# Inner layer's and gate's bias moved into the weights' column sums, membership matrices kept in a table

## The diff under test

The normalized rows of the expert part carry a constant: `nbb` gets `LN_UP` added, so that `XN` holds (x_hat + 1) times 1024. Every column of the scaled `W1` and `Wg` gets the total bias divided by 512 added to each element, and the bias product is taken with `ln_b - ln_g`. Since x_hat sums to zero over a row, the product then holds the bias by itself. The four bias matmuls of `up`, the tiles `b1s` and `c2row`, the function `bias1_parts`, and the addition in `logits` go. `one_hot` writes into a table of 79 membership matrices (in `raw` and `sq`), in pass 1 alone; passes 2 and 3 read it. The buffers of pass 3 that lay in `raw` and `sq` (`OUT`, `FH`, `HS`, `GEL`, the late turned rows) move into weight tiles that are no longer used and into the ring of `X2`.

```diff
@@ -67,7 +67,7 @@
 GEL_RING = 8
 
 Y_LN, Y_H = 2.0 ** 8, 2.0 ** 13
-ROOT_D = 22.63
+ROOT_2D = 32.0
 
 
 class Tile:
@@ -330,8 +330,6 @@
         G = [sb(f"G{i}", [P, 2 * D], F16) for i in range(2)]
         G += [area[:, 22 * D + D * i:23 * D + D * i].bitcast(F16) for i in range(GRING - 2)]
 
-        Sm = [sb(f"Sm{i}", [P, P], F16) for i in range(GRING)]
-
         Sl = [sb(f"Sl{i}", [P, D]) for i in range(2)]
         X = [sb(f"X{i}", [P, D]) for i in range(2)]
         R = [sb(f"R{i}", [P, D]) for i in range(2)]
@@ -348,9 +346,6 @@
         scl = sb("scl", [P, X_RING])
         st6 = sb("st6", [P, 6])
         mv = sb("mv", [P, X_RING, 2])
-        c2row = sb("c2row", [P, P], F16)
-        b1s = sb("b1s", [P, D], F16)
-        b1h = sq[0:2, 3, 0:D // 2].bitcast(F16)
 
 
         psA = [ps(f"psA{i}", [P, D]) for i in range(2)]
@@ -409,6 +404,13 @@
         smat = view(P * 28, T, NP_)
         iu = view(P * 29, T, 2 * T)
 
+        sm_rows = raw.rearrange("p a c n -> p (a c n)").bitcast(F16)
+        sm_more = sq.rearrange("p c n -> p (c n)").bitcast(F16)
+
+        def members(t):
+            k = t.t
+            return sm_rows[:, P * k:P * (k + 1)] if k < 64 else sm_more[:, P * (k - 64):P * (k - 63)]
+
         NB = 0
         nI = view(NB, NP_, 2 * NF).rearrange("p (k two) -> p k two", two=2)
         nZ, nCZ, nR, nSL, nDG = (view(NB + P * (2 + i), NP_, NF) for i in range(5))
@@ -449,11 +451,11 @@
         XN = ring(16 * D, 2)
         GEL = ring(18 * D, 2)
         Z = ring(20 * D, 2)
-        rawf = raw.rearrange("p a c n -> p (a c n)")
-        OUT = [rawf[:, D * i:D * (i + 1)] for i in range(2)]
-        FH = [rawf[:, D * (2 + i):D * (3 + i)].bitcast(F16).rearrange("p (a n) -> p a n", a=2) for i in range(2)]
-        HS = [rawf[:, D * (4 + i):D * (5 + i)] for i in range(2)]
-        GEL += [sq[:, i, :] for i in range(4)] + [rawf[:, D * i:D * (i + 1)] for i in (6, 7)]
+        old = {n: WT[n].rearrange("p a c n -> p (a c n)").bitcast(F32) for n in ("n2", "s1", "s2")}
+        OUT = [old["s2"][:, D * i:D * (i + 1)] for i in range(2)]
+        FH = [old["s2"][:, D * (2 + i):D * (3 + i)].bitcast(F16).rearrange("p (a n) -> p a n", a=2) for i in range(2)]
+        HS = [old["s1"][:, D * i:D * (i + 1)] for i in range(2)]
+        GEL += [old["s1"][:, D * i:D * (i + 1)] for i in (2, 3)] + [old["n2"][:, D * i:D * (i + 1)] for i in range(4)]
 
 
         HTR = []
@@ -467,10 +469,7 @@
             return words.bitcast(F16).rearrange("p (a c n) -> p a c n", a=2, c=KC)
 
         HT_LATE = [as_turned(area[:, 8 * D + D * i:8 * D + D * (i + 1)]) for i in range(max(LATE[0], LATE[1]))]
-        spare = WT["s1"].rearrange("p a c n -> p (a c n)").bitcast(F32)
-        HT_LAST = [as_turned(spare[:, D * i:D * (i + 1)]) for i in range(4)]
-        HT_LAST += [as_turned(sq[:, i, :]) for i in range(4)]
-        HT_LAST += [as_turned(rawf[:, D * i:D * (i + 1)]) for i in (6, 7)]
+        HT_LAST = [as_turned(X2[X2_RING - LATE[2] + i]) for i in range(LATE[2])]
 
         def turned_rows(t, l):
             k = late_place(t, l)
@@ -1077,10 +1076,6 @@
             def scales(c, k):
 
                 dve.wait_ge(s_nrm, k)
-                if c == C["w1"]:
-
-                    link(dve.tensor_reduce(small[:, 2:3], b1b[:, :], AX.X, ALU.max, apply_absolute_value=True))
-                    link(dve.tensor_scalar(nrm[:, c:c + 1], small[:, 2:3], 1.0 / 32, nrm[:, c:c + 1], ALU.mult, ALU.max))
                 bits = nrm[:, c:c + 1].bitcast(U32)
                 link(dve.tensor_scalar(expo[:, :], bits, 0x7F800000, None, ALU.bitwise_and))
                 link(dve.tensor_scalar(downs[:, c:c + 1], expo[:, :].bitcast(F32), 0.5 / WUP, None, ALU.mult))
@@ -1143,6 +1138,7 @@
             def bias_columns():
 
                 dve.wait_ge(s_bload, 16 * 15)
+                link(dve.tensor_tensor(bcol[:, :], bcol[:, :], gcol[:, :], ALU.subtract))
                 for c in range(KC):
                     link(dve.tensor_scalar(bmat[:, c, :], ones[:, :], bcol[:, c:c + 1], None, ALU.mult))
                 dve.tensor_scalar(small[:, 0:1], ones[:, 0:1], 1.0, None, ALU.mult).then_inc(s_bm, 1)
@@ -1172,14 +1168,16 @@
                 dve.wait_ge(s_wload[m % 2], 64 * (m // 2 + 1))
                 dve.wait_ge(s_ffb, 2)
                 link(dve.tensor_tensor(b1b[:, :], psA[1][:, :], b1b[:, :], ALU.add))
-                link(dve.tensor_copy(bgb[:, :], psA[0][:, 0:EXPERTS]))
+                link(dve.tensor_scalar(b1b[:, :], b1b[:, :], 1.0 / D, None, ALU.mult))
+                link(dve.tensor_scalar(bgb[:, :], psA[0][:, 0:EXPERTS], 1.0 / D, None, ALU.mult))
                 for c in range(KC):
-                    link(dve.tensor_scalar(w[:, c, :], w[:, c, :], gcol[:, c:c + 1], None, ALU.mult))
+                    link(dve.scalar_tensor_tensor(w[:, c, :], w[:, c, :], gcol[:, c:c + 1], b1b[:, :], ALU.mult, ALU.add))
                 dve.tensor_scalar(small[:, 0:1], ones[:, 0:1], 1.0, None, ALU.mult).then_inc(s_wgain, 1)
 
             def gate_gain():
                 for c in range(KC):
-                    link(dve.tensor_scalar(wgs[:, c, :], wgr[:, c, :], gcol[:, c:c + 1], None, ALU.mult))
+                    link(dve.scalar_tensor_tensor(wgs[:, c, :], wgr[:, c, :], gcol[:, c:c + 1], bgb[:, :],
+                                                  ALU.mult, ALU.add))
                 dve.tensor_scalar(small[:, 0:1], ones[:, 0:1], 1.0, None, ALU.mult).then_inc(s_wgain, 1)
 
             def gate_norm():
@@ -1195,23 +1193,12 @@
                                               wg16[:, :, 0:EXPERTS], ALU.mult, ALU.subtract))
 
                 c1 = C["w1"]
-                link(dve.tensor_scalar(small[:, 3:4], nrm[:, c1:c1 + 1], ROOT_D, small[:, 2:3], ALU.mult, ALU.add))
+                link(dve.tensor_scalar(small[:, 3:4], nrm[:, c1:c1 + 1], ROOT_2D, None, ALU.mult))
                 link(dve.tensor_scalar(small[:, 3:4], small[:, 3:4], 1.0, None, ALU.max))
                 link(dve.tensor_scalar(expo[:, :], small[:, 3:4].bitcast(U32), 0x7F800000, None, ALU.bitwise_and))
                 link(dve.tensor_scalar(downs[:, CB:CB + 1], expo[:, :].bitcast(F32), 0.5 / FF_UP, None, ALU.mult))
                 link(dve.tensor_scalar(ups[:, CB:CB + 1].bitcast(U32), expo[:, :], 0x7F800000, None, ALU.bitwise_xor))
                 link(dve.tensor_scalar(ups[:, CB:CB + 1], ups[:, CB:CB + 1], FF_UP, None, ALU.mult))
-
-            def bias1_parts():
-
-                c1 = C["w1"]
-                link(dve.memset(c2row[:, :], CARRY))
-                link(dve.memset(b1s[:, :], 0.0))
-                link(dve.tensor_scalar(sq[0:2, 0, :], b1b[0:2, :], ups[0:2, c1:c1 + 1], LN_UP / CARRY, ALU.mult, ALU.mult))
-                link(dve.tensor_copy(b1h, sq[0:2, 0, :]))
-                link(dve.tensor_tensor(sq[0:2, 1, :], sq[0:2, 0, :], b1h, ALU.subtract))
-                link(dve.tensor_scalar(sq[0:2, 2, :], b1h, iden[0:2, 0:1], None, ALU.mult))
-                link(dve.scalar_tensor_tensor(b1s[0:2, :], sq[0:2, 1, :], iden[0:2, 1:2], sq[0:2, 2, :], ALU.mult, ALU.add))
 
             def last_scales():
                 c1, c2 = C["w1"], C["w2"]
@@ -1393,7 +1380,7 @@
                      + [(WSTEP(C["w1"]) - 1, gain, None), (WSTEP(C["w1"]), gate_gain, None),
                         (STEP_GATE + 2, gate_norm, None),
                         (STEP_GATE + 3, gate_parts, None),
-                        (STEP_GATE + 5, bias1_parts, None), (STEP_GATE + 7, last_scales, None),
+                        (STEP_GATE + 7, last_scales, None),
                         (STEP_GATE + 9, bias2_parts, None),
                         (STEP_SLOTS - 2, unplaced_nodes, None),
                         (STEP_SLOTS, node_ranks, None), (STEP_SLOTS + FREE_STEPS, slots_by_node, None),
@@ -1404,11 +1391,8 @@
 
             def one_hot(t, l):
 
-                s = ph[l]
-                i = t.slot(GRING)
-                after(dve, s.agg, (t + (1 - GRING)).n)
-                dve.tensor_scalar(Sm[i][:, :], iota16[:, :], colT[:, t.t:t.t + 1], rowval[:, 0:1],
-                                  ALU.is_equal, ALU.mult).then_inc(s.smat, 1)
+                dve.tensor_scalar(members(t), iota16[:, :], colT[:, t.t:t.t + 1], rowval[:, 0:1],
+                                  ALU.is_equal, ALU.mult).then_inc(ph[l].smat, 1)
 
             def carry_lo(t, l):
                 s = ph[l]
@@ -1460,7 +1444,8 @@
                     sev(late_tile(k, l - 1), l - 1)
 
                 late_steps = [(-3 if l == 1 or k < LATE[1] - 1 else 0, sev_late, k) for k in range(LATE[l - 1])]
-                run_plan(T, [(5, lambda t, l=l: one_hot(t, l)), (1, lambda t, l=l: turn(t, l)),
+                built = [(5, lambda t, l=l: one_hot(t, l))] if l == 1 else []
+                run_plan(T, built + [(1, lambda t, l=l: turn(t, l)),
                                       (2, lambda t, l=l: hlo(t, l)), (0, lambda t, l=l: ylo(t, l)), (3, lambda t, l=l: carry_lo(t, l)),
```

(21 more changed lines are left out.)

## What the kernel has to compute

```python
def reference(x, ...):
    x = x + gnn(layernorm(x))
    x = x + ffn(layernorm(x))
    return x

def gnn(h):                          # three layers
    for l in range(3):
        h_neigh = segment_sum(h[src], dst) / max(deg, 1)
        r = relu(h @ W_self[l] + h_neigh @ W_neigh[l] + b[l])
        h = r / max(norm(r), 1e-12)
    return h

def ffn(x):                          # 8 experts, hidden 64 each, the best two taken
    xn = layernorm(x) * ln_g + ln_b
    logits = xn @ Wg                                    # 512 x 8
    top_p, top_i = top_k(softmax(logits), 2); conf = top_p / sum(top_p)
    h = gelu(einsum('bsd,edh->bseh', xn, W1) + b1)      # 512 x (8*64)
    o = einsum('bseh,ehd->bsed', h, W2) + b2
    return layernorm(x + sum_k conf_k * o[top_i_k]) * out_g + out_b
```

## Baseline

| | before |
|---|---|
| median of 3 runs | 2141.41 us (2140.08 to 2141.87) |
| profiled execution, own time | 2143.21 us |
| its span in the trace | 2141.1 us |
| mean granted TensorE clock | 0.983 of full |
| PE busy | 2019.5 us (94%) |
| DVE busy | 1708.2 us (80%) |
| POOL busy | 1270.3 us (59%) |
| ACT busy | 1015.4 us (47%) |

### Profiler output for the unedited kernel

One profiled execution on the slowest core, in us unless ns is written; L12 is line 12 of the kernel. 1 busy time (PEld: TensorE's weight loads), 2 busy tenths in 40 slices (PEclk: granted clock), 3 DMA queues, 4 the chain that ended last, 5 costly groups with the idle time before them and its releaser, 6 DMA issues.

```text
span 2141.1 us, 44044 instructions
## 1 busy us (share of the span) xinstructions
PE 2019.5 (94%) x15231; PEld 1136.2 (53%) x15237; DVE 1708.2 (80%) x4183; ACT 1015.4 (47%) x1794; POOL 1270.3 (59%) x1396
## 2 busy tenths in 40 slices
PE   6999899997999999997999999997699999999996
PEld 3444444443444444443444444443477777777774
DVE  7678986555888888885888888875689999999985
ACT  4454333333443344443343334444677777677751
POOL 2884117684556566553444444443678888888865
PEclk9999999998999999999999999999899999999999
DMA  6664349963555555554666666664768989989973
GB/s 206 167 173 130 119 139 137 141 125 118 173 175 172 177 173 173 174 174 137 209 219 216 221 218 214 217 217 152 212 157 175 186 174 173 179 175 185 170 105 48
DMA packets 246210, 364.12 MB, mean 170 GB/s; under 512 B 115577, under 2 KB 115751, under 8 KB 245991
## 3 DMA queue, kind: packets, MB, share of 16 engines
q1 hardware_dynamic: 185175, 195.88, 35.4%
q0 software_dynamic: 60816, 165.43, 29.7%
HBM read 175.81 MB, written 165.31 MB: 159 GB/s over the span
## 4 chain that ended last, share of the span: by engine, by line
PE 56%; POOL 22%; issue 9%; DVE 5%; ACT 3%; DMA 3%; SPq 0%; POOLq 0%; DVEq 0%; ACTq 0%
PE psS L525 23%; PE psY L525 23%; POOL out_dram L863 4%; PE psT L1728 4%; POOL node_info L698 4%; POOL X L791 3%; POOL zr L854 2%; PE psY L1824 2%; POOL G L775 2%; POOL area L775 2%; DMA y_rows<-YB 2%; PE psA L1783 1%; PE psA L1782 1%; POOL scl L844 1%; POOL w_n L834 1%
## 5 line engine op out<-in xcount | busy, mean ns | idle before, releaser
L525 PE MATMUL psY<-w_n,HT 128*128 128x512 f16 x2664 | 617.9, 382 | 11.5 <-ACT HT L928 9.6
L525 PE MATMUL psS<-w_s,HT 128*128 128x512 f16 x2664 | 611.2, 379 | 1.0 <-DVE SB L1322 1.0
L525 PEld LDWEIGHTS psY<-w_n,HT 128*128 128x128 f16 x2664 | 261.1, 98 | 331.8 <-ACT HT L928 14.4
L525 PEld LDWEIGHTS psS<-w_s,HT 128*128 128x128 f16 x2664 | 251.5, 98 | 263.8 <-DVE SB L1322 1.2
L955 ACT ACTIVATE RR<-R 128x512 f32<-128x512 f32 x237 | 149.5, 631 | 304.4 <-DVE R L1431 302.5
L807 POOL DMA_INDIRECT y_rows<-YB,poutT x158 | 161.4, 1021 | 190.1 <-DVE YB L1310 158.0
L1322 DVE SCALAR_TENSOR_TENSOR SB<-psS,downs,bias 128x512 f32<-128x512 f32 x237 | 177.7, 750 | 70.0 <-PE psS L525 68.2
L800 POOL TENSOR_TENSOR scl<-ssm,halfpow 128x1 f32<-128x1 f32 x158 | 88.6, 561 | 238.9 <-DVE ssm L1449 238.9
L525 PE MATMUL psS<-w_w,raw 128*128 128x512 f16 x948 | 217.5, 379 | 0.8 <-ACT raw L1045 0.8
L1310 DVE SCALAR_TENSOR_TENSOR YB<-psY,YB 128x512 f16<-128x512 f32 x237 | 162.5, 686 | 51.9 <-ACT YB L921 51.7
L963 ACT ACTIVATE HH<-RR,scl 128x512 f16<-128x512 f32 x158 | 114.0, 722 | 150.1 <-POOL scl L800 150.1
(11 more groups left out here) (323 smaller groups left out, 3801.6 us busy)
## 6 DMA issues: line engine op xcount, KB each, us to landing
self_rows<-SB SPq DMA_DIRECT2D x236, 256.0 KB, 2.0
Sl<-self_rows SPq DMA_DIRECT2D x158, 256.0 KB
area<-in_x_dram SPq DMA_DIRECT2D x78, 256.0 KB, 5.0
y_rows<-YB SPq DMA_DIRECT2D x78, 256.0 KB
out_dram<-obb SPq DMA_DIRECT2D x78, 256.0 KB, 4.2
raw<-in_L_gnn_W_neigh_dram SPq DMA_DIRECT2D x12, 256.0 KB
raw<-in_L_gnn_W_self_dram SPq DMA_DIRECT2D x12, 256.0 KB, 4.0
y_rows<-YB,poutT POOLq DMA_INDIRECT x158, 3.0
```

The source lines that it names most:

```text
L525: mm = eng.matmul(acc, lhs[:, a, c, :], w[:, bpart, c, :], start=(c == 0 and n == 0), stop=(stop and c == KC - 1 and n == 2))
```

## A guess before measuring

The prediction took GpSimd to set the pace in pass 3, with TensorE and DVE just behind, and TensorE in passes 1 and 2. It summed 0.5 + 8 + 1 to about 9 us less: 2132 us, range 2119 to 2142.

## Timing with the edit

Change in run time: -0.35%.

| | before | after |
|---|---|---|
| median | 2141.59 us (2138.16 to 2146.72, 8 runs) | 2133.39 us (2130.77 to 2136.59, 8 runs) |
| ratio after/before | | 0.9965, 95% interval 0.9956 to 0.9974 |
| span of the profiled execution | 2141.1 us | 2131.9 us |

The account below looks back on a forecast made before the run.

Parts of the forecast that it names:

- pass 0 stood in it with 0.5 us: Pass 0: losing a few small DVE instructions was counted as under 1 us, entered in the sum as 0.5 us.
- pass 3 stood with 8 us: Pass 3, where the change was said to act: 8 us of the sum, from TensorE's saved matmul time.
- third term: The last figure of the sum 0.5 + 8 + 1: 1 us, with no place in the kernel stated.
- a few small: Pass 0: the DVE instructions that the change removes there, counted as under 1 us.
- Passes 1 and 2 were forecast to give nothing: Passes 1 and 2: the chain runs through TensorE's matmuls alone, so removing DVE's `one_hot` from pass 2 is worth almost nothing.
- GpSimd sets the pace: Pass 3: GpSimd waits for no engine and makes up nearly the whole chain, with TensorE and DVE just behind.
- a third to a half: Pass 3: the share of TensorE's 18 us expected to shorten the kernel, entered as 8 us.
- TensorE's 18 us: Pass 3: four 128-column matmuls fewer a tile, 0.22 us each tile, over 79 tiles 18 us.
- The price of one matmul: Pass 3: eight 128-column TensorE matmuls take 0.45 us in a row, so four fewer save 0.22 us a tile.
- less contention with DVE for GpSimd: Pass 3: one of two sources of the counted part of the 18 us, with no size of its own.
- the last steps: Near the end of pass 3: GpSimd has no more gathers and TensorE leads; second source, with no size of its own.
- DVE's 0.30 us a tile: Pass 3: DVE loses the 0.30 us of `one_hot` and gains one small instruction for each four tiles.

## Review

### Why the time fell by 7.5 us, and where the prediction was right by luck

The forecast was 2132 us, and 2133.39 us was measured; before it was 2141.59 us. The total came out right, but two terms of its sum were wrong in opposite directions: pass 0 stood in it with 0.5 us and gave 4.1, pass 3 stood with 8 us and its matmuls gave 2.4. That the sum fits is luck. Its third term, 1 us, had no row and no account behind it, and no run shows it.

**The main cause of the gain lies in pass 0, and the forecast had put it at under 1 us: wrong.** The function that split the inner bias into f16 parts ran seven small DVE instructions in a row, each waiting for the last, from 215.2 to 218.76 us, at a point where DVE, filled up with the slot tables, was the engine that everything waited for. With that work alone put back into the new kernel, unread, the ratio to the kernel before went from 0.9965 to 0.9984: 4.1 of the 7.5 us. In the traces it takes 37.6 to 37.7 us from tile 28 to tile 34 of pass 0 with these instructions and 34.3 us without them, four traces each. The forecast counted these instructions as "a few small" ones and gave no row of the stretch where they stand. The chain of waits from 214 to 220 us of the kernel before shows them one after the other.

**Passes 1 and 2 were forecast to give nothing: right.** From the first gather of pass 1 (5.7 us ahead) to the end of pass 2 (5.5 us ahead) nothing was gained. `one_hot` computed again, unread, in passes 2 and 3 left the ratio at 0.9965.

**In pass 3, that GpSimd sets the pace was read rightly.** It waited for no engine ahead of its gathers and its output DMA, and its own instructions and issue gaps filled the chain. Without the four bias matmuls a tile, and with nothing else changed, the pace, from one output DMA to the next, stayed at 7.458 us a tile against 7.459 us; with two small GpSimd instructions taken out, it fell to 7.286 us, and GpSimd then waited for DVE. Busy shares would have named the wrong engine. From 1640 to 1940 us of the kernel before (PE, PEld, DVE, ACT, POOL busy and instructions, then clock, DMA share, GB/s):

```profile
1640.00:1940.00 300.00, 290.35 (x3695) 216.51 (x3693) 286.54 (x823) 211.36 (x452) 259.64 (x292) 1.00 0.90 177
```

DVE is busy 96% and TensorE 97% here and GpSimd 87%, yet GpSimd is the one that sets the pace. The Trainium skill, Perfetto Trace Analysis, Identifying the Most-Contended Engine, takes the occupancy of VectorE, ScalarE and GpSimd as the measure of which engine binds; in this stretch the measurement decides otherwise, since GpSimd's issue gaps, 0.3 us ahead of each gather and 0.18 us ahead of the output's DMA, count as idle and are no slack. Together they are 32.4 us of these 300 us, and with them GpSimd is taken up for 97%. DVE, at 96%, had room: it waited for GpSimd's scale (`scl`) ahead of its residual sum, here from 1640 to 2060 us (us in total, times, longest):

```profile
DVE area L1480 <- POOL scl L844: 6.4, 13, 0.5
```

**What the change is worth in pass 3 was over-sized: the forecast took 8 us, a third to a half of TensorE's 18 us.** Leaving out the bias matmuls alone gave 2.4 us (ratio 0.9989, 0.9978 to 0.9999). Of this 1.9 us lies in the last 14 tiles, where GpSimd has no gathers left and TensorE leads (more than half of the chain from 2060 us on is its own). The price of one matmul was right: eight of 128 columns take 0.45 us, 0.056 us each. By the Trainium skill, TensorE: Matmul & The Clock Gate, "Wait — 56ns, not 53.3ns?", one of 128 columns takes 55.6 ns at the full clock; the trace agrees. What failed was the share of it that could reach the end. The forecast gave two reasons for "a third to a half", neither with a number. The first, less contention with DVE for GpSimd, doesn't show: the output's indirect DMA took 1.90 us on average in both kernels from 1640 us to 1940 us (1900 and 1907 ns), and GpSimd was busy 259.64 and 259.35 us of the 300. The second, the last steps, is where the gain is: as long as GpSimd set the pace, the share was nil (7.459 and 7.458 us a tile), and behind it the tiles came 6.52 us apart in place of 6.74.

**DVE's 0.30 us a tile were mis-read too.** The duration of `one_hot` overlaps the next instruction, which starts after 0.21 us, and `one_hot` had filled a wait between the search for the largest logits and the search for their places. Its removal gave 0.09 us between the two searches (0.29 to 0.20 us) and 0.07 us a tile by the mean of the whole piece, and the added bias instruction took 0.05 us a tile back. With `one_hot` put back into passes 2 and 3 of the new kernel, unread, the ratio was the new kernel's own, 0.9965. In the new kernel the stretch from 1640 to 1940 us reads:

```profile
1640.00:1940.00 300.00, 284.50 (x3553) 208.99 (x3551) 283.85 (x800) 213.35 (x458) 259.35 (x293) 1.00 0.93 179
```

DVE's busy time over 300 us fell by 2.7 us, about 0.07 us for each of 40 tiles, with the added bias instruction in it. The small net saving is also why taking the two instructions from GpSimd did not raise the worth of the change: with them gone DVE led, at 7.286 us a tile before and 7.275 us after. With a DVE instruction that depends on neither search put between them, the new kernel without the two GpSimd instructions fell by 21 us more, from 2124.13 to 2102.91 us, and TensorE led, at 6.93 us a tile.

Of the 7.5 us, the bias work on DVE accounts for 4.1 us and the matmuls for 2.4 us, each measured alone, each with an interval of 2 to 3 us to either side. The 1 us that is left is smaller than that, and isn't settled. The two single profiles differ by 9.2 us, more than the 7.5: starts wander from trace to trace, at tile 28 of pass 0 by up to 2.6 us in kernels with the same code up to there, and from late in pass 2 to the eighth tile of pass 3 by up to 2.8 us. Distances within a stretch wander less. By them the change is worth 3.3 us from tile 28 to 34 of pass 0, 5.5 us from tile 28 to the end of that pass (means of four traces with the seven instructions and four without), 1.0 us over 48 tiles of pass 3, and 2.6 us over its last 14 (75.5 and 72.9 us; 73.6 us with only the matmuls gone). Where the last 0.7 us of these 2.6 come from was not tried alone.

### What to carry to other kernels

Look at each place where a change removes an instruction, also the one-time ones: in a setup stage that interleaves with tiles, a chain of seven small instructions, once, on the engine that leads was worth more here than 316 matmuls on an engine that mostly didn't (4.1 and 2.4 us). Find the leading engine by who waits for nobody, counting its issue gaps as work, and give an engine behind it no share of its saving while the leader stands. And count a removed instruction by the distance from its start to the next one's, with and without it: if it stood between a producer and its consumer, part of the wait comes back in its place. The same goes for one that is added: put behind its producer, it cost 0.20 us here, though the next one starts 0.08 us behind it.

### What the runs showed of the hardware

- A DVE instruction that reads the result of a small one just ahead of it, with a semaphore between them, starts 0.20 us behind it (MAX8 to its reader); an independent one starts 0.08 us behind MAX8. Filling two such gaps of a tile, with a wait for ScalarE beside them, was worth 0.36 us of 7.28 us.
- GpSimd's indirect DMA with addition into the output took 1.68 to 2.17 us, 1.90 on average, in pass 3 of the kernels with all of GpSimd's work, and 1.64 us in those with two small instructions less on the same engine. There its gather of `X` took longer in turn, 1.39 us against 1.01, behind a wait for DVE of 0.8 us a tile. GpSimd's busy time a tile fell by 0.5 us, less than the 0.63 us of the two instructions. Why the DMAs changed is open.
- TensorE stops at about 245 us of pass 0, for 3.4 us in the four traces with the seven small instructions and for 2.8 us in the four without. The mean granted clock in the 4 us around its new start was at the 1.2 GHz level in one trace (0.50), between the levels in six (twelve products of 512 columns took 4.2 to 5.3 us), and in one of those with the shorter stop it stayed at full (the twelve took 2.76 us). The twelve took 4.45 us both in traces with the seven instructions and without them; what decides it is open.
